# Attention scores from 32-row strips of one K stack in place of four masked copies

## The edit

The four masked copies `k_one` go, with the steps that made them. The K stack is written once, unmasked, into `k_st`. Every score matmul takes only its head's 32 rows of `q_st` and `k_st` as operands, by the slices of `strip`. The mask matmul of the Q fills (`identb`, `neg`) stays over all 128 rows. The slots of the schedule are written anew for all stages; the new numbers for the second attention are shown, the others are left out.

```diff
-HEAD_BY = ("act", "dve", "dve", "act")
-HEAD_ENGINES = tuple(sorted(set(HEAD_BY)))
...
 ROUTE_STEPS = (("pe", "logits"), ("act", "aff"), ("dve", "route"), ("act", "route_exp"), ("dve", "route_end"),
                ("pe", "wT"), ("act", "wT_out"), ("sp", "spread0"), ("sp", "spread1"))
 QKV_STEPS = (("pool", "keep"),) + tuple(
-    (who, step, pair, which, *more) for pair in range(2) for which in range(2)
-    for who, step, *more in (("pe", "qk"), ("act", "qk_hi"), ("dve", "qk_stack")) + which * tuple(
-        (HEAD_BY[j], "k_head", j) for j in range(QUAD))) + (("pe", "v"), ("act", "v_out"))
+    (who, step, pair, which) for pair in range(2) for which in range(2)
+    for who, step in (("pe", "qk"), ("act", "qk_hi"), ("dve", "qk_stack"))) + (("pe", "v"), ("act", "v_out"))
 TAIL0 = tuple(("pe", "down", k) for k in range(NU0 - LAG0, NU0)) + (("act", "y_out"), ("pe", "y_tok"), ("dve", "x_up"))
 TAIL1 = tuple(("pe", "down", j) for j in range(NJ - LAG, NJ)) + tuple(
     (who, step, e) for e in range((NJ - LAG - 1) // HC, E1) for who, step in (("dve", "combine"), ("pool", "add"))) + (
...
     "attn1": (
-        ("tail1", 3, 1, 0, 0, 0, 0, 0, 0, 0, 0, 0, 2, 3),
-        ("ln", 4, 1, 5, 0, 5, 5, 4, 5),
-        ("qkv", 4, 1, 9, 6, 6, 7, 6, 6, 7, 7, 7, 7, 7, 8, 9, 8, 8, 9, 8, 11, 12, 14, 10, 8, 9),
+        ("tail1", 3, 1, 0, 0, 0, 0, 0, 0, 0, 2, 0, 2, 3),
+        ("ln", 4, 1, 5, 0, 5, 4, 4, 5),
+        ("qkv", 4, 1, 7, 6, 5, 6, 6, 6, 6, 8, 7, 8, 8, 9, 8, 8, 9),
         ("bias", 4, 0, 2),
-        ("bias", 4, 1, 9),
-        ("end1", 4, 0, 20, 20, 20, 23, 25, 18, 27, 23),
-        ("ln", 5, 0, 28, 31, 29, 32, 31, 31),
-        ("route", 5, 0, 33, 35, 33, 36, 35, 37, 43, 31, 31),
+        ("bias", 4, 1, 7),
+        ("end1", 4, 0, 18, 21, 24, 24, 25, 16, 25, 18),
+        ("ln", 5, 0, 29, 37, 29, 32, 31, 31),
+        ("route", 5, 0, 33, 34, 34, 37, 34, 40, 43, 33, 37),
     ),
     "end": (
-        ("tail1", 5, 1, 2, 2, 3, 3, 3, 2, 3, 3, 4, 7, 3),
...
 FILL_ORDER = "qqqqkkqkqkqqkqkqqkqkqqkkqkqqkqqqkkkqkqkqqkkkkkkk"
-NEGATE_AT = (2, 5, 9, 12, 19, 27, 35, 42)
-TURN_AT = (3, 6, 10, 15, 21, 30, 36, 43)
-ROWS_AT = (3, 5, 11, 15, 21, 29, 36, 42)
-PV0_AT = (11, 11, 19, 24, 26, 34, 36, 39, 42, 47, 49, 49)
-TAKE0_AT = (24, 38, 51)
-
-PV1_AT = (3, 6, 8, 10, 12, 15, 18, 19, 21, 24, 24, 27, 29, 31, 34, 34)
-TAKE1_AT = (17, 40)
+NEGATE_AT = (3, 5, 9, 12, 19, 29, 36, 42)
+TURN_AT = (3, 6, 10, 16, 21, 30, 38, 43)
+ROWS_AT = (3, 5, 11, 16, 21, 30, 36, 42)
+PV0_AT = (11, 11, 19, 24, 27, 31, 36, 39, 42, 46, 49, 54)
+TAKE0_AT = (22, 38, 57)
+
+PV1_AT = (3, 7, 9, 10, 12, 14, 16, 19, 21, 23, 25, 26, 28, 30, 36, 40)
+TAKE1_AT = (17, 38)
 
 
 def schedule():
...
             def __init__(self, n, stack):
                 self.wa_hi, self.wa_lo = (sb(f"wa{n}_{part}", [P, NBA, P], F32R, stack) for part in ("hi", "lo"))
 
-                self.k_one = sb(f"k_one{n}", [P, NQ, QUAD, S], F32R, stack)
+                self.k_st = sb(f"k_st{n}", [P, NQ, S], F32R, stack)
                 self.parts = sb(f"parts{n}", [P, 2, 2, HALF], F32R, stack)
                 self.o_turn = sb(f"o_turn{n}", [P, GQ, PC], F32, stack)
                 self.aT_hi, self.aT_lo = (sb(f"aT{n}_{part}", [P, HALF], F32R, stack) for part in ("hi", "lo"))
...
             ins.then_inc(v_ps, 1)
             read_when(v_ready, 2 * vt.a + 2, 7)
 
-        def wait_heads(eng, half, a, quad):
+        def strip(hp, j):
+            return slice(PC * (2 * hp + j), PC * (2 * hp + j + 1))
+
+        def wait_stacks(eng, half, a, quad):
 
             eng.wait_ge(stack_ready, 4 * (a + half) + 2 * (quad // 2) + 2)
-            for who in HEAD_ENGINES:
-                eng.wait_ge(heads_ready[who], HEAD_BY.count(who) * (2 * (a + half) + quad // 2 + 1))
 
         def pe_scores_q(eng, n):
 
             i, hp, tiles = Q_FILLS[n]
             (h, quad), b = ITEMS[i], pair_of["scores_q", n]
-            wait_heads(eng, h, 0, quad)
+            wait_stacks(eng, h, 0, quad)
             wait_bank(eng, 2 * b, 2 * b + 1)
             done = 0
             for m, qt in enumerate(tiles):
                 w = (qt + 1) * P
                 for j in range(2):
-                    eng.matmul(pair[b][:, j, done:done + w], q_st[:, quad, qt * P:(qt + 1) * P], mem0.k_one[:, quad, 2 * hp + j, 0:w],
+                    eng.matmul(pair[b][:, j, done:done + w], q_st[strip(hp, j), quad, qt * P:(qt + 1) * P], mem0.k_st[strip(hp, j), quad, 0:w],
                                start=(m == 0), stop=True, skip_group_check=True)
                 done += w
             for j in range(2):
...
             for m, kb in enumerate(blocks):
                 q0 = P if on_diagonal(n) and m else 0
                 for j in range(2):
-                    ins = eng.matmul(pair[b][:, j, m * HALF:m * HALF + HALF - q0], mem0.k_one[:, quad, 2 * hp + j, kb * P:(kb + 1) * P],
-                                     q_st[:, quad, h * HALF + q0:(h + 1) * HALF], start=(m == 0), stop=True, skip_group_check=True)
+                    ins = eng.matmul(pair[b][:, j, m * HALF:m * HALF + HALF - q0], mem0.k_st[strip(hp, j), quad, kb * P:(kb + 1) * P],
+                                     q_st[strip(hp, j), quad, h * HALF + q0:(h + 1) * HALF], start=(m == 0), stop=True, skip_group_check=True)
             ins.then_inc(st_ready, 1)
             read_when(p0_full, n + 1, 2 * b, 2 * b + 1)
...
         def pe_scores1(eng, n):
             h, quad, hp, kp = FILLS1[n]
             b = pair_of["scores1", n]
-            wait_heads(eng, max(h, kp), 2, quad)
+            wait_stacks(eng, max(h, kp), 2, quad)
             wait_bank(eng, 2 * b, 2 * b + 1)
             for m in range(2):
                 kb = 2 * kp + m
                 for j in range(2):
-                    ins = eng.matmul(pair[b][:, j, cols(m)], mem1.k_one[:, quad, 2 * hp + j, kb * P:(kb + 1) * P], q_st[:, quad, cols(h)],
+                    ins = eng.matmul(pair[b][:, j, cols(m)], mem1.k_st[strip(hp, j), quad, kb * P:(kb + 1) * P], q_st[strip(hp, j), quad, cols(h)],
                                      start=(m == 0), stop=True, skip_group_check=True)
             ins.then_inc(s1_ps, 1)
             who = "act" if n in FILL_ON_ACT else "dve"
...
             eng.wait_ge(qk_ps, n + 1)
             if n >= 2:
                 eng.wait_ge(stack_ready, n - 1)
-                if which == 1:
-                    for who in HEAD_ENGINES:
-                        eng.wait_ge(heads_ready[who], HEAD_BY.count(who) * (n // 2))
             c_s = C_QS if which == 0 else C_KS
             src = bank[qk_banks(vt, quads, which)].rearrange("p (i s) -> p i s", i=2)
             if which == 1:
...
             n, mem = part_use(vt, quads, which), mems[vt.layer]
             c_lo = C_QLO if which == 0 else C_KLO
             part = mem.parts[:, n % 2, :, :]
-            dst = q_st[:, 2 * quads:2 * quads + 2, cols(vt.c)] if which == 0 else part
+            dst = (q_st, mem.k_st)[which][:, 2 * quads:2 * quads + 2, cols(vt.c)]
             eng.wait_ge(part_ready, n + 1)
             eng.scalar_tensor_tensor(dst, bank[qk_banks(vt, quads, which)].rearrange("p (i s) -> p i s", i=2), bias[:, c_lo:c_lo + 1],
                                      part.bitcast(F32), ALU.mult, ALU.add).then_inc(stack_ready, 1)
-
-        def k_head(eng, vt, quads, which, j):
-
-            n, mem = part_use(vt, quads, which), mems[vt.layer]
-            dst, src, mask = mem.k_one[:, 2 * quads:2 * quads + 2, j, cols(vt.c)], mem.parts[:, n % 2, :, :], bias[:, C_HEAD + j:C_HEAD + j + 1]
-            eng.wait_ge(stack_ready, n + 1)
-            if HEAD_BY[j] == "act":
-                ins = eng.activation(dst, src.bitcast(F32), ACT.Copy, scale=mask)
-            else:
-                ins = eng.tensor_scalar(dst, src.bitcast(F32), mask, None, ALU.mult)
-            ins.then_inc(heads_ready[HEAD_BY[j]], 1)
 
         def dve_maximum(eng, n):
             i, hp, tiles = Q_FILLS[n]
```

More of the change, by code:

```diff
@@ L212 @@
     "start": (
-        ("ln", 0, 0, 4, 10, 4, 2, 13, 7),
-        ("cut", 0, "dve", 5, 6, 4),
-        ("cut", 1, "dve", 0, 8, 6),
+        ("ln", 0, 0, 3, 17, 4, 8, 17, 6),
+        ("cut", 0, "dve", 6, 5, 3),
+        ("cut", 1, "dve", 2, 4, 4),
     ),
     "ffn0 0 0": (
[L218 to L223, removed]
@@ L224 @@
-        ("cut", 7, "pool", 11, 11, 12),
-        ("cut", 8, "pool", 6, 2, 9),
-        ("raw", 1, "sp", 0),
[L227 to L232, removed]
+        ("route", 0, 0, 0, 0, 0, 0, 2, 0, 0, 0, 0),
+        ("cut", 2, "pool", 0, 0, 1),
+        ("cut", 3, "dve", 6, 5, 7),
+        ("cut", 4, "pool", 0, 1, 0),
@@ L233 @@
+        ("cut", 5, "dve", 4, 9, 16),
+        ("cut", 6, "pool", 9, 12, 9),
+        ("cut", 7, "pool", 11, 18, 12),
+        ("cut", 8, "pool", 8, 4, 14),
+        ("raw", 1, "sp", 0),
+        ("raw", 2, "sp", 2),
+        ("raw", 3, "sp", 3),
+        ("raw", 4, "sp", 8),
+        ("ln", 0, 1, 0, 1, 1, 3, 4, 7),
+        ("route", 0, 1, 8, 9, 9, 14, 4, 11, 13, 8, 16),
+        ("spread", 0, 0, 7, 7),
     ),
```

(96 more changed lines are left out.)

## The computation

```python
x = x + 0.5 * L0_ffn(layernorm(x))      # 32 experts of width 64, 8 chosen, and a shared one
x = x + L0_attn(layernorm(x))           # causal softmax attention
x = x + 0.5 * L0_ffn(layernorm(x))
x = x + 0.5 * L1_ffn(x)                 # 8 experts of width 512, 2 chosen
x = x + L1_attn(x)                      # relu attention, normalised by the row sum; its output
                                        # is layernorm(x + attn @ w_out + b_out) * gamma + beta
x = x + 0.5 * L1_ffn(x)
# both attentions: 16 heads of width 8
scores = einsum('bhqd,bhkd->bhqk', q, k) / sqrt(8)
w0 = softmax(where(causal, -1e6, scores))          # layer 0
w1 = relu(scores); w1 = w1 / (sum(w1) + 1e-6)      # layer 1
attn = einsum('bhqk,bhkd->bhqd', w, v)
```

## The kernel as it stood

| what | value |
|---|---|
| median of 3 runs | 372.32 us (370.2 to 388.7) |
| the profiled execution's own time | 372.09 us |
| its span on the slowest core, core 2 | 370.3 us |
| spans of the 8 cores | 364.7 to 370.3 us |
| mean granted TensorE clock of the cores | 0.931 to 0.958 |
| TensorE (PE) busy | 311.7 us, 84% |
| VectorE (DVE) busy | 250.9 us, 68% |
| ScalarE (ACT) busy | 223.9 us, 60% |
| GpSimd (POOL) busy | 97.0 us, 26% |
| row maximum on VectorE, L1225 | 25.1 us, 32 times, mean 817 ns |
| masked K copies on VectorE, L1214 | 7.2 us, 16 times, mean 484 ns |

### One profiled run, no edit

How to read it: one execution, slowest core, us unless ns; L and a number is a source line. 1 busy time by engine, 2 the same in 40 slices (tenths; PEclk the granted TensorE clock), 3 DMA queues, 4 the chain that set the end, 5 groups by cost and what they waited for, 6 DMA issues and landing times.

```text
span 370.3 us, 7566 instructions; the slowest of 8 cores (364.7 to 370.3 us)
## 1 busy us (share of the span) xinstructions
PE 311.7 (84%) x2380; PEld 268.1 (72%) x2380; DVE 250.9 (68%) x687; ACT 223.9 (60%) x467; POOL 97.0 (26%) x119
## 2 busy tenths in 40 slices
PE   0579899976998867668878999999999998899995
PEld 0468789765666547567767899999867665889994
DVE  4466687765787733455578777978764745888884
ACT  2454555536343364136636699889879564777992
POOL 5123030021111130016332235542330030334343
PEclk9999999967899995969889999999999998999998
DMA  6489354000000010777473520110000000301100
GB/s 147 131 175 204 86 124 107 2 0 0 2 2 2 30 17 4 161 194 160 132 185 81 146 95 0 68 51 0 1 3 2 2 2 1 115 4 58 58 17 14
DMA packets 21447, 23.89 MB, mean 65 GB/s; under 512 B 3714, under 2 KB 17442, under 8 KB 21410
## 3 DMA queue, kind: packets, MB, share of 16 engines
q1 hardware_dynamic: 21410, 23.41, 24.9%
HBM read 22.46 MB, written 0.95 MB: 63 GB/s over the span
## 4 chain that ended last, share of the span: by engine, by line
PE 60%; DVE 15%; issue 7%; DMA 6%; ACT 6%; POOL 3%; SPq 1%; POOLq 0%; DVEq 0%; ACTq 0%
PE pair L581 9%; PE pair L583 8%; PE pair L582 8%; PE pair L682 6%; PE bank L862 4%; PE bank L581 4%; PE pair L846 3%; DMA wb<-weights 3%; PE pair L780 3%; PE bank L583 3%; PE bank L582 3%; PE bank L831 2%; PE pair L810 2%; DVE rmax L1225 2%; PE bank L663 2%
## 5 line engine op out<-in xcount | busy, mean ns | idle before, releaser
L581 PE MATMUL pair<-xnT_hi,w_hi 128*128 128x256 f32 x216 | 73.8, 342 | 1.7 <-DVE prod L1160 1.7
L582 PE MATMUL pair<-xnT_lo,w_hi 128*128 128x256 f32 x216 | 63.5, 294 | 0.0
L583 PE MATMUL pair<-xnT_hi,w_lo 128*128 128x256 f32 x216 | 63.5, 294 | 0.0
L1142 DVE TENSOR_TENSOR h_lo<-hid,h_hi 128x256 fp32r<-128x256 f32 x112 | 53.7, 510 | 8.5 <-ACT h_hi L963 8.3
L959 ACT ACTIVATE hid<-pair,bias 128x256 f32<-128x256 f32 x104 | 48.2, 473 | 7.7 <-PE pair L583 6.9
L955 ACT ACTIVATE gate<-pair,bias 128x256 f32<-128x256 f32 x64 | 29.7, 472 | 34.0 <-PE pair L583 31.2
L581 PEld LDWEIGHTS pair<-xnT_hi,w_hi 128*128 128x128 f32 x216 | 43.8, 203 | 3.4 <-DVE prod L1160 1.9
L682 PE MATMUL pair<-hid,w_down 128*128 128x256 f32 x128 | 39.9, 408 | 7.1 <-DVE hid L1136 7.1
L582 PEld LDWEIGHTS pair<-xnT_lo,w_hi 128*128 128x128 f32 x216 | 43.9, 203 | 1.2
L583 PEld LDWEIGHTS pair<-xnT_hi,w_lo 128*128 128x128 f32 x216 | 43.7, 203 | 0.0
L963 ACT ACTIVATE h_hi<-hid 128x256 fp32r<-128x256 f32 x96 | 39.2, 413 | 0.0
(11 more groups left out here) (179 smaller groups left out, 727.1 us busy)
## 6 DMA issues: line engine op xcount, KB each, us to landing
wb<-weights SPq DMA_DIRECT2D x32, 256.0 KB, 5.0
stage<-in_w SPq DMA_DIRECT2D x24, 256.0 KB, 4.8
wb<-weights SPq DMA_DIRECT2D x8, 512.0 KB, 3.8
w_down<-in_w SPq DMA_DIRECT2D x4, 256.0 KB, 7.1
stage<-in_wa SPq DMA_DIRECT2D x4, 256.0 KB, 4.5
heads<-aT SPq DMA_DIRECT2D x2, 256.0 KB, 3.5
x<-in_x SPq DMA_DIRECT2D x2, 128.0 KB, 4.1
row<-in_rows SPq DMA_DIRECT2D x1, 256.0 KB, 5.3
```

Source lines behind the costliest of these rows:

```text
L581: eng.matmul(o, w_hi_, v_hi, start=start, stop=False, **kw)
L582: eng.matmul(o, w_hi_, v_lo, start=False, stop=False, **kw)
L583: return eng.matmul(o, w_lo_, v_hi, start=False, stop=stop, **kw)
L1142: return eng.tensor_tensor(h_lo[:, m, :], hidden(vt, k), h_hi[:, m, :].bitcast(F32), ALU.subtract)
```

## On the chip

Change in run time: +1.5%.

The changed kernel took 378.33 us (median of 4 runs, 375.43 to 379.1), the kernel before in the same comparison 371.38 us; the ratio is 1.0153, with a 95% interval of 1.0102 to 1.0205. The change made the kernel slower by 1.5% by the ratio, 7.0 us by the medians; that it is slower is clear of the noise, whether it is slower by 2% is not. The forecast of 361 us, with a range of 352 to 371, missed on the wrong side. The two profiled executions took 372.09 and 375.43 us, so they show about half of the difference between the medians.

The account below looks back on a forecast made before the run. The prediction took the kernel to be bound by TensorE in the second attention. From 372.3 us it took 6 for the second attention, 4 for the first and 1 for the masked copies: 361 us, range 352 to 371.

Parts of the forecast that it names:

- half of 33 us of score matmuls: First attention: score matmuls of 16.8 and 16.3 us halve, saving 16 us, of which 4 us is counted in the total.
- strongest way to the other side: Both attentions: clock falls towards 0.53 or shape changes drain the array; ten us lost in each, 381 us; slower 0.09.
- TensorE was nearly always busy there only while its clock was at half: First attention: TensorE 5.81 us busy only while its clock is 0.53; the stage hangs as much on row maximum and small steps.
- gaps before the score matmuls: First attention: changes of array shape cost something, as these gaps show; no separate size given.
- 80 ns for each of the 128 score matmuls: Second attention: about 80 ns instead of 158 each, 10 us less of 20.2 us, about 6 us reaching the end.
- The mechanism: Second attention: two heads of a fill on different 32-row strips, into different banks, overlap as the value matmuls do.
- the chain of waits nearly all score and value matmuls: Second attention: the chain of waits is nearly all score matmuls and value matmuls in turn, TensorE busy 5.74 us of 6.
- their removal: Masked copies vanish, 11.0 us on ScalarE and 7.2 us on VectorE, mostly beside TensorE work: 1 us gained.

## Looking back

### Why the prediction was wrong

The main cause of the slower time is TensorE's granted clock in the first attention. With the 32-row score matmuls it is 0.50 (1.2 GHz) for most of that stage, where the kernel before runs at 1.00 (2.4 GHz) from 105 us at the latest. Cutting only the operands of those matmuls to 32 rows, with the old schedule and the masked copies kept, made the clock 0.50 from 105 to 135 us on every core and the time 383.38 us against 371.83. Putting the masked copies and the full rows back in the changed kernel's first attention made the clock 1.00 again from 105 to 135 us on every core and shortened that stage from 65.2 to 59.1 us, means over the cores; the kernel then took 373.72 us.

**The first attention.** The prediction took half of 33 us of score matmuls as saved and counted 4 us of it at the end. This is the step that failed: it priced the stage at the clock of before. The stage got longer by 5.0 us in the mean of the cores, and by 9.2 us on core 0, the slowest of the changed kernel. On the slowest cores, with half the clock for most of the stage, the score matmuls were busy 30.4 us instead of 33.1; the value matmuls, untouched, rose from 12.3 to 19.8 us, and the mask matmuls from 8.5 to 10.1. The prediction did name this as its strongest way to the other side, a clock that falls towards 0.53 because strips light few rows, but gave slower 9 in 100, and it expected such a loss in both attentions. It also read two things wrongly. It said that TensorE was nearly always busy there only while its clock was at half, but before, at the full clock from 102 to 126 us, TensorE was still busy 5.1 to 5.6 us of every 6, so the stage had little room for a slower TensorE. And it put gaps before the score matmuls down to changes of the array's shape, where the profile puts those gaps (2.0 and 1.9 us) down to waits for VectorE and ScalarE.

**What the clock answers to.** The clock did not simply stay where it was at the start of the stage: in the changed kernel it came back to full on every core for a few microseconds between 89 and 101 us. Then it fell again, on core 0 in the stretch from 96 to 102 us, where TensorE was busy 4.87 us of 6, and stayed at half from 102 to 114 us with TensorE busy 6.00 us of 6. The kernel before had the full clock from 102 to 108 us with TensorE busy 5.09 us of 6. Issuing the score matmuls twice on the same strips left it at 0.50 from 105 to 150 us on five of eight cores, though one core had 0.90 and 0.89 from 105 to 135; so too few of them was not the main reason. Score matmuls over 64 rows, most of them running alone, also gave 0.50 on seven cores, and times about 20 us longer than before; so side-by-side strips most of the time are not needed for it. Strips in the Q fills alone (64 of 160 score matmuls) gave 0.86 and 0.80 and 378.0 us against 372.64. Together they point to the rows that the score matmuls leave unused. But rows alone do not settle it: in the second attention the same strips leave the clock at or near 1.00. There the value matmuls, which use all rows, are busy 18.2 us beside 12.3 us of strips; in the first attention 19.8 beside 30.4. Whether that is the difference was not run, and what the chip itself counts is not shown by these runs.

The Trainium skill ("TensorE: Matmul & The Clock Gate", Part 1: The HAM clock gate) says that the throttled clock is the default and that activity releases it. The trace agrees as far as the fall at the start of the stage goes: on the slowest cores the clock fell at about 77 us, and from 72 to 78 us TensorE was busy only 3.47 us of 6 in the kernel before and 3.60 in the changed one. The Trainium skill ("TensorE: Matmul & The Clock Gate", Why this matters for your kernels) has it as a rule to leave no long idle gaps between bursts of matmuls. Here gaps do not tell the two kernels apart: from 84 to 132 us TensorE never idled longer than 1.2 us at a time on any core of the changed kernel, which was mostly at half the clock, and up to 2.1 us in the kernel before, which got the full one. So gaps were not what kept the clock down; the measurement decides.

**The second attention.** The prediction expected 80 ns for each of the 128 score matmuls, 10 us less busy time, and 6 us of it at the end. The mechanism was right: heads on different strips run side by side, and the clock was full again from 282 us on. The size was off, in two steps. First, the busy time fell from 20.2 to 12.3 us, 96 ns for each: a fill of two heads took 0.43 us in the chain of waits instead of 0.48 to 0.71, and only where both head pairs follow each other did eight matmuls take 0.45 us instead of 0.95. Second, less of it reached the end. With only this part of the change the kernel took 369.69 us against 371.83, a ratio of 0.9931, that is about 2.5 us. The prediction called the chain of waits nearly all score and value matmuls, but they were 25.0% and 26.1% of it from 262 to 308 us before, so some 11.5 us of score matmuls stood on it and not 20.2. In the changed kernel they were 14.9% of it from 272 to 316 us, 6.6 us, and waits for the relu took part of the gain: 1.96 us for two fills on ScalarE and 1.24 for one on VectorE, while the value matmuls keep their 1.00 us for 16. The Trainium skill ("TensorEngine Tiling (Array Packing)", Performance Considerations) says that tiling makes TensorE faster but not the emptying of PSUM; the trace agrees, with 1022 ns for a relu fill on ScalarE before and 1026 after.

**The masked copies.** The prediction gave their removal 1 us. The two parts on strips alone multiply to 1.0289 x 0.9931 = 1.022, and the whole change measured 1.0153; by that the removal of the copies and the new slots together gave back about 0.65%, 2.4 us. The uncertainty of the three ratios together is about as large as that, so even its sign is not certain, and the two were not run apart. With full rows and copies put back into the first attention, in the new slots, the kernel was 0.4% slower than the kernel before. The changed kernel also starts its first attention 2.0 us later in the mean of the cores (74.7 against 72.7 us), and with only the operands cut 0.4 us later; what makes it late was not run.

### What to carry to other kernels

Before a matmul is cut to fewer rows, look at the granted clock of its stage, and look again afterwards, not only at TensorE's busy share: a stage can lose the full clock by it, and then everything on TensorE pays. Put strips where the clock holds with them (the second attention here, 0.7% faster) and leave the full rows, with their zeros, where it does not. And price untouched neighbours too: the value matmuls lost 7.5 us here, more than the 2.7 us that the score matmuls gained. A mean over all cores guards against reading the size of an effect from one core: the first attention lost 9.2 us on one and 2.2 on another.

### What the runs showed of the hardware

- Score matmuls of the first attention over 128, 64 and 32 rows, with the old schedule, ran at a granted clock of 1.00, 0.50 and 0.50 from 105 to 120 us on the slowest cores, with TensorE 13.53, 15.00 and 15.00 us busy of 15.
- Rows of zeros are not the same as rows left out: the masked copies multiply 96 rows by zero, and with them the kernel had the full clock and took 371.83 us, against 383.38 with those rows left out of the first attention.
- Two heads on different 32-row strips ran side by side even though each writes all 128 output partitions, in a bank of its own: 4 matmuls of 256 columns in 0.43 us instead of 0.48 to 0.71. With the fills of both head pairs in a row four strips ran at once, and 8 such matmuls took 0.45 us, 56 ns each, at the full clock.
- A busy TensorE can stay at half the clock: in the changed kernel 0.50 from 102 to 114 us with 6.00 us busy of every 6, in the kernel before 1.00 from 102 to 108 us with 5.09 busy.
